# A per-pixel scale spread over the partitions by DMA instead of matmuls, with new order tables

**Profiler page.** How to read it: one execution, slowest core, us unless ns; L and a number is a source line. 1 busy time by engine, 2 the same in 40 slices (tenths; PEclk the granted TensorE clock), 3 DMA queues, 4 the chain that set the end, 5 groups by cost and what they waited for, 6 DMA issues and landing times.

```text
span 1782.6 us, 33048 instructions; the slowest of 8 cores (1752.5 to 1782.6 us)
## 1 busy us (share of the span) xinstructions
PE 1482.8 (83%) x13265; PEld 774.5 (43%) x13265; DVE 1449.2 (81%) x1485; ACT 1282.7 (72%) x1849; POOL 1110.7 (62%) x475
## 2 busy tenths in 40 slices
PE   0369999999998898999989999889759879847775
PEld 0244445445554454445544555445434333333332
DVE  5839877798898978988879889898938998869774
ACT  0028968798797897977979879788838766636553
POOL 2009867697697877977869769797807777640000
PEclk9569878899999999999999999999879999968887
DMA  9920110101101011011010110200078999956996
GB/s 301 324 83 21 58 48 25 60 25 48 60 25 60 25 60 48 29 56 48 38 59 25 48 58 27 60 24 25 25 200 228 261 258 263 253 135 126 184 185 132
DMA packets 119016, 179.13 MB, mean 100 GB/s; under 512 B 8400, under 2 KB 72016, under 8 KB 115536
## 3 DMA queue, kind: packets, MB, share of 16 engines
q1 hardware_dynamic: 118864, 177.03, 37.0%
HBM read 125.88 MB, written 51.12 MB: 99 GB/s over the span
## 4 chain that ended last, share of the span: by engine, by line
DVE 26%; PE 21%; ACT 21%; DMA 14%; issue 9%; POOL 4%; SPq 4%; ACTq 0%; POOLq 0%; DVEq 0%
DVE ps L1400 14%; PE ps L1052 11%; ACT arena L758 9%; DMA arena<-v_scratch 5%; DMA arena<-in_x 4%; POOL arena L652 4%; DMA x_scratch<-arena 4%; ACT arena L733 3%; DVE arena L1380 3%; ACT arena L782 2%; ACT ps L743 2%; PE ps L1308 2%; ACT arena L705 1%; SPq L550 1%; ACT arena L769 1%
## 5 line engine op out<-in xcount | busy, mean ns | idle before, releaser
L652 POOL TENSOR_TENSOR arena<-arena 128x1024 f32<-128x1024 f32 (+1 forms) x384 | 901.7, 2352 | 256.6 <-ACT arena L758 214.3
L1400 DVE SCALAR_TENSOR_TENSOR ps<-arena,dw,ps 128x1024 f32<-128x1024 f32 (+1 forms) x672 | 821.2, 1275 | 163.9 <-ACT ps L743 160.2
L1052 PE MATMUL ps<-arena 128*128 128x512 f32 x1728 | 838.0, 628 | 0.7 <-ACT arena L733 0.5
L758 ACT ACTIVATE arena<-arena,dw 128x1024 f32<-128x1024 f32 (+1 forms) x432 | 473.7, 1142 | 1.0 <-POOL arena L652 1.0
L1052 PEld LDWEIGHTS ps<-arena 128*128 128x128 f32 x1728 | 325.5, 200 | 335.6 <-issue 327.5
L733 ACT ACTIVATE arena<-ps,bias_u 128x512 f32<-128x512 f32 x288 | 197.0, 684 | 151.9 <-PE ps L1052 151.5
L1064 PEld LDWEIGHTS ps<-ident,arena 128*128 128x128 f32 x762 | 93.9, 145 | 138.6 <-issue 64.0
L1064 PE MATMUL ps<-ident,arena 128*128 128x128 f32 x762 | 120.6, 284 | 30.9 <-DVE arena L1380 19.7
L1308 PE MATMUL ps<-arena 128*26 128x128 f32 (+1 forms) x1536 | 117.4, 465 | 31.0 <-DVE arena L1646 29.8
L680 POOL TENSOR_TENSOR arena<-arena 128x1024 f32<-128x1024 f32 x32 | 76.2, 2382 | 100.7 <-ACT arena L886 56.3
L782 ACT ACTIVATE arena<-ps 128x512 f32<-128x512 f32 (+1 forms) x191 | 112.3, 590 | 28.6 <-PE ps L1064 28.4
(11 more groups left out here) (178 smaller groups left out, 1485.7 us busy)
## 6 DMA issues: line engine op xcount, KB each, us to landing
arena<-in_x SPq DMA_DIRECT2D x24, 1024.0 KB, 11.9
arena<-in_x SPq DMA_DIRECT2D x16, 1536.0 KB, 9.3
arena<-in_x SPq DMA_DIRECT2D x32, 768.0 KB, 10.9
v_scratch<-arena SPq DMA_DIRECT2D x45, 512.0 KB, 3.1
arena<-v_scratch SPq DMA_DIRECT2D x32, 576.0 KB, 12.7
arena<-x_scratch SPq DMA_DIRECT2D x95, 192.0 KB, 5.0
out<-arena SPq DMA_DIRECT2D x128, 78.0 KB
x_scratch<-arena SPq DMA_DIRECT2D x32, 256.0 KB, 8.0
```

What stands on the lines that cost most here:

```text
L652: nc.gpsimd.tensor_tensor(acc, acc if z > 1 else part(e - 1), part(e), ALU.add).then_inc(pool_step, 1)
L758: A(prod[:, slot, r0 * W:r1 * W].rearrange("p (r w) -> p r w", w=W), ubuf[:, m, r0 + dy:r1 + dy, dx:dx + W], ACT.Copy, scale=dw[:, m, 3 * ...
L1052: ins = mm(ps[:, 4 + t % 2, :], wc[:, k, P * m:P * (m + 1)], xin[:, odd, k, TILE * j:TILE * (j + 1)], start=(k == 0), stop=(k == G - 1))
L1400: V.scalar_tensor_tensor(out=dst if last else acc, in0=ubuf[:, m, r0 + dy:r1 + dy, dx:dx + W], scalar=dw[:, m, 3 * dy + dx:3 * dy + dx + 1 ...
```

**Old kernel.**

- time, median of 3 runs: 1780.02 us (1779.62 to 1786.82)
- the profiled execution: 1784.36 us, span 1782.6 us on core 1
- spans of the 8 cores: 1752.5 to 1782.6 us
- busy over the span: PE 83%, DVE 81%, ACT 72%, POOL 62%
- period of a block in the loop (774.5 to 846.9 us): 72.4 us
- granted TensorE clock, mean of core 1: 0.903

**Reference program.**

```python
x = x + attention_block(_gn(x), ...)       # layer 0: the change is in its first pass
x = x + dynamic_depthwise7x7(_gn(x), ...)  # layer 1

def attention_block(x, wq, wk, wv, dwq, dwk, dwv, scale, ln1_w, ln1_b, ln2_w, ln2_b):
    x_norm = _layernorm_c(x, ln1_w, ln1_b)      # mean and variance over the channels, for each pixel
    q = _dwconv3x3(_conv1x1(x_norm, wq), dwq)
    k = _dwconv3x3(_conv1x1(x_norm, wk), dwk)
    v = _dwconv3x3(_conv1x1(x_norm, wv), dwv)
    # q, k normalised over the pixels, 8 heads of 48 channels
    attn = softmax(einsum('bndl,bnel->bnde', q, k) * scale)
    return _layernorm_c(einsum('bnde,bnel->bndl', attn, v), ln2_w, ln2_b)
```

**Patch.**

`rstd` of blocks 1 to 15 is written to a small DRAM buffer by two DMAs and read back by two more, each of which gives every partition the same 512 values; `normalise` reads them from SBUF. Block 0 still uses the matmuls. The step tables of all engines are new.

```diff
--- before.py
+++ after.py
@@ -55,22 +55,21 @@
 
 
 
-CENTRE_AT = {3: 0, 6: 1, 9: 2, 12: 3, 15: 4}
-LATE_CENTRE_AT = {0: 5}
-YSQ_AT = {5: 0, 6: 1, 9: 2}
-STATS_AT = 11
-STATS_COPY_AT = 11
-VARIANCE_AT = (1, 3)
-INVERT_AT = (2, 3)
-NORMALISE_AT = {(4, 0): 0, (4, 2): 1}
-ROOT_AT = 13
-SPREAD_AT = (14, 15)
-TURN_AT = {7: 0, 8: 1, 9: 2, 12: 3, 13: 4, 16: 5, 17: 6}
-LATE_TURN_AT = {0: 7, 1: 8, 2: 9, 3: 10, 4: 11, 6: 12}
-SQUARE_AT = {3: 0, 8: 1, 13: 2, 17: 3}
-PROD_AT = {2: (0, 1, 2), 4: (3, 4), 5: (5,), 6: (6, 7), 7: (8,), 8: (9, 10), 9: (11, 12),
-           10: (13,), 11: (14,), 12: (15, 16, 17), 13: (18,), 14: (19, 20), 15: (21, 22)}
-LATE_PROD_AT = {0: (23, 24), 1: (25, 26)}
+CENTRE_AT = {5: 0, 7: 1, 10: 2, 13: 3, 16: 4}
+LATE_CENTRE_AT = {2: 5}
+YSQ_AT = {0: 0, 3: 1, 5: 2}
+STATS_AT = 7
+STATS_COPY_AT = 7
+VARIANCE_AT = (0, 7)
+INVERT_AT = (2, 0)
+NORMALISE_AT = {(3, 3): 0, (4, 0): 1}
+ROOT_AT = 14
+TURN_AT = {7: 0, 8: 1, 10: 2, 12: 3, 13: 4, 14: 5}
+LATE_TURN_AT = {0: 6, 1: 7, 2: 8, 3: 9, 5: 10, 6: 11, 7: 12}
+SQUARE_AT = {4: 0, 10: 1, 14: 2, 16: 3}
+PROD_AT = {2: (0, 1, 2), 3: (3, 4), 6: (5, 6), 7: (7, 8), 8: (9, 10, 11, 12), 10: (13, 14, 15), 11: (16,), 12:
+           (17,), 13: (18, 19), 15: (20,), 16: (21, 22), 17: (23, 24)}
+LATE_PROD_AT = {0: (25,), 1: (26,)}
 QUAD = 32
 
 T2 = HW // TILE
@@ -151,6 +150,7 @@
             return ctx.enter_context(nc.semaphore(name))
 
         v_dram = nc.dram_tensor("v_scratch", (C, HW), F32, kind="Internal").ap()
+        scale_dram = nc.dram_tensor("scale_scratch", (PX,), F32, kind="Internal").ap()
         x1_dram = nc.dram_tensor("x1_scratch", (CL, PADDED, W), F32, kind="Internal").ap()
 
         ps = ctx.enter_context(nc.psum_tensor("ps", [P, 8, 512], F32))
@@ -230,7 +230,7 @@
         accv, o = carve(o, G, PX)
         tail, o_tail_end = carve(o, M9, W)
         prod, o = carve(o, PROD_SLOTS, PX)
-        o += PX
+        scale, o = carve(o, HALVES, TILE)
         o_end_acc = o
         wc, o = carve(o, G, M9 * P)
         o_qkT = o
@@ -326,6 +326,8 @@
         rvar_ready = sem("rvar_ready")
         rstd_ready = sem("rstd_ready")
         bc_ready = sem("bc_ready")
+        scale_out = sem("scale_out")
+        scale_in = [sem(f"scale_in{j}") for j in range(HALVES)]
         xn_ready = [sem(f"xn_ready{j}") for j in range(HALVES)]
         u_ready = sem("u_ready")
         u_evicted = sem("u_evicted")
@@ -508,6 +510,17 @@
                 if i != 0:
                     store_chunk(i - 1, 2)
                 store_chunk(i, 0)
+                if i < NB - 1:
+
+                    sp.wait_ge(rstd_ready, i + 2)
+                    sp.wait_ge(xn_ready[HALVES - 1], i + 1)
+                    for h in range(HALVES):
+                        sp.dma_start(scale_dram[TILE * h:TILE * (h + 1)].rearrange("(r w) -> r w", w=W),
+                                     rstd2[QUAD * ROWS_T // RB * h:P:QUAD, 0]).then_inc(scale_out, 16)
+                    sp.wait_ge(scale_out, 16 * HALVES * (i + 1))
+                    for j in range(HALVES):
+                        sp.dma_start(scale[:, j], scale_dram[TILE * j:TILE * (j + 1)].unsqueeze(0).broadcast_to([P, TILE])
+                                     ).then_inc(scale_in[j], 16)
                 store_chunk(i, 1)
                 if i < NB - 2:
 
@@ -1122,11 +1135,6 @@
                         bank6_free()
                         stats(i + 1, 1 - odd)
                         bank6_by(stats_copied, i + 2)
-                    if t in SPREAD_AT and more:
-                        j = SPREAD_AT.index(t)
-                        bank6_free()
-                        spread(i + 1, j)
-                        bank6_by(xn_ready[j], i + 2)
                     if t in LATE_TURN_AT and i not in (0, 1):
                         late = LATE_TURN_AT[t]
                         if late < TURNS:
@@ -1374,10 +1382,13 @@
 
             def normalise(n, j):
 
-                dve.wait_ge(bc_ready, n * 2 + j + 1)
+                if n == 0:
+                    dve.wait_ge(bc_ready, j + 1)
+                else:
+                    dve.wait_ge(scale_in[j], 16 * n)
                 for g in range(G):
                     px = xin[:, n % 2, g, TILE * j:TILE * (j + 1)]
-                    ins = V.scalar_tensor_tensor(out=px, in0=px, scalar=gn_mean[:, g, 0:1], in1=ps[:, 6, :],
+                    ins = V.scalar_tensor_tensor(out=px, in0=px, scalar=gn_mean[:, g, 0:1], in1=scale[:, j] if n else ps[:, 6, :],
                                                  op0=ALU.subtract, op1=ALU.mult)
                 ins.then_inc(xn_ready[j], 1)
```

**Estimate beforehand.** No engine is full: waits between in-order queues set the period, TensorE nearest its limit. Blocks fall from 72.4 to about 69 us, 51 us over 15 blocks less 6 us drain: 1780 to 1735 us, range 1697 to 1779 us.

**Outcome.** The edit cost 2.5% of the run time.

The changed kernel takes 1822.82 us (median of 4 runs, 1818.73 to 1837.78) against 1782.34 us for the kernel before, measured beside it: 1.0247 times as long, with a 95% interval of 1.0204 to 1.0289. It is slower by about 40 us. Ratios and intervals here are taken from fast runs alone, without those that took longer at a lowered clock on one die or both, while a median covers all runs, so the two need not match exactly.

A forecast was written before the change was run, and what follows sets the result against it.

The forecast's parts named there:

- what comes in: Between the root and the normalise: a chain of two DMAs, 5 to 7 us in all, mostly hidden by the new tables.
- the chain of two DMAs: Between the root and the normalise: 2 to 3 us for each DMA, 5 to 7 us in all.
- 1 us for the first square of a block: The first square now comes at step 0, right when the x load lands; 1 us allowed for that.
- 7 us of VectorE's work behind the last block: VectorE finishes the last block some 7 us later, which the drain pays; 6 us of drain taken off the gain.
- VectorE's work at 63.0 us a block: In each main-loop block VectorE needs 63.0 us, so the period can't fall below about 64 us.
- the matmuls and the waits for the shared bank: On TensorE, spread matmuls 3.0, idle before them 3.8, transposes' wait 1.1 us a block: all goes, at most 7.9.
- the 3.4 I had counted: Main-loop block falls from 72.4 to about 69 us: 3.4 us times 15 blocks is 51 us.
- it would mostly fit behind the new tables: The DMA chain starts after ScalarE's step 14, VectorE's convolution moves later, so its 5 to 7 us should mostly fit.
- the strongest way to the other side: Scale lands about 4 us late for each block's normalise: loses 1 us a block, about 1800 us; slower by over 0.5%: 0.15.
- VectorE's convolution two tiles later: The new tables move VectorE's convolution work two tiles later, making room for the DMA chain.

**Why the prediction was wrong.**

I had forecast 1735 us, faster by 45 us; the kernel took 1823 us, slower by 40.

**The main cause.** The change moves the scale from PSUM to SBUF, so the normalise reads both of its tensors from SBUF, and most of them then wait for GpSimd's adds: 0.74 us became 2.06 us in the mean and 2.8 us in the median. With that operand alone put back into PSUM, and the DMAs and new order left as they are, the kernel took 1710 us instead of 1823; with GpSimd's adds cut short instead, and the operand still in SBUF, it took 1704 us in the one run made. The operand alone, put into the kernel before, made that 5% slower (1859 us). How much the operand costs depends on the new step tables as well, as told below.

**The step that failed** is the one that counted what comes in. The prediction named the chain of two DMAs, 1 us for the first square of a block and 7 us of VectorE's work behind the last block, and kept VectorE's work at 63.0 us a block. The diff shows that the third input of the normalise changes from PSUM to SBUF, and the profile before shows GpSimd busy 57.2 of 72.4 us of every block, with SBUF adds. That term, about 8 us a block (112.7 us of normalise for 56 of them, so 12.1 us for the six of a block, in place of 4.1), was missing. Over 15 blocks it is 120 us; putting the operand back won about 106 us, by the two ratios to the kernel before, 1.0247 and 0.9653, of some 1783 us.

In the Trainium skill, the page "SBUF — State Buffer", section "Who interferes with whom", says that VectorE has one SBUF read port of its own and one shared with GpSimd, and that "A DVE instruction with two SBUF inputs contends with a GpSimd instruction that reads SBUF". The traces agree: 0.74 us when GpSimd rests and a median of 747 ns when its adds are cut short, 2.78 us in a stretch of adds, 0.74 us with one input in PSUM, also in the middle of adds. The same page of the Trainium skill, in its section "SBUF: two separate sides", calls the pair an exclusive lock that the first to start holds for the whole instruction. Taken strictly, an add of 2.37 and a normalise of 0.69 us (three of them take 2.06) would alternate every 3.06 us; the trace has 2.78 us. So some 0.3 us of the two run side by side, and the measurement decides.

**What was right: the gain on TensorE.** I had put the matmuls and the waits for the shared bank at up to 7.9 us a block and expected the block at 69 us. With the operand in PSUM it took 67.8 us in the new order, and the kernel 0.9653 of the time before, a gain of some 62 us where I had forecast 45. The mechanism was real, and at 4.6 us a block (72.4 to 67.8) larger than the 3.4 I had counted; the new cost was larger still. The 6 to 7 us allowed for VectorE finishing later behind the last block were right too: from the start of the last group of normalises to the end of the span are 589.1 us (from 1230.14 us) where it was 582.8 (from 1199.77 us), 6 us more. The 1 us allowed for the first square, which comes earlier in the new tables, was not measured by itself.

**Right in size, wrong in its place, and not decisive: the DMA chain.** I had estimated 5 to 7 us, and it took 6.3, though as 1.54 us for the write and 4.18 for the read and not 2 to 3 each. That it would mostly fit behind the new tables was wrong: VectorE was ready 3.0 us after the root's end (767.98 less its idle time of 3.31, against 761.65 us), and waited 3.3 us a block, close to the 4 us I had named as the strongest way to the other side. I had read the tables as moving VectorE's convolution two tiles later; they move it by one tile for four of the six chunks, and they put the normalise earlier in VectorE's own order, before step 3 of chunk 3 in place of step 0 of chunk 4. With the old tables, and the operand in PSUM, VectorE waited for the scale 3.1 us in 700 us, against 35.5 with the new. But the chain isn't the main cause: without any DMA the kernel still took 1811 us, and with the operand in PSUM it was 3.5% faster than before in spite of that wait.

**What I did not foresee: the order.** The price of the contention depends on where the normalise meets GpSimd's adds. With the old step tables the second of its two groups falls into a pause of GpSimd and costs 2.06 us; with the new ones the second falls among adds (8.34 us) and the first partly (4.18 us). So the DMAs with the old tables took 1771 us (0.9984 of before, interval 0.9897 to 1.0071), and with the new tables 1823. With the operand in PSUM the two orders can't be told apart (1704 and 1710 us). So the loss of this change needs both the SBUF operand and the new tables: with the old tables the operand only ate up what the freed TensorE gave, and with the new ones it cost more than that.

**Left open.** The PSUM runs read VectorE's own accumulator, not the scale, so they show what the operand costs and not a way to have the scale there by DMA. Of the kernels that do the whole computation, none was measurably faster than the one before. Nor was it tried whether the new order with GpSimd's adds moved away from the normalise wins back its share.

**What to carry to other kernels.**

When a change moves an operand from PSUM to SBUF, cost the instruction again: check whether VectorE now reads two tensors from SBUF, and how busy GpSimd is with SBUF adds at that step. Do this again when the order of work changes, since the price depends on where the two meet. Read not the mean but the spread of one instruction's duration: here a group with a median of 2.8 us, whose fastest member took 0.74, was waiting for GpSimd while the profile counted it as busy. And a wait can give little back when it is taken away: here VectorE waited 3.3 us a block for the scale, and without that wait its start moved into GpSimd's way, and the block came down by 1 us.

**What the runs showed of the hardware.**

- A VectorE `scalar_tensor_tensor` on 128x512 float32 with both tensors in SBUF took about 0.74 us with GpSimd idle (0.69 us each in a row of three) and 2.78 us in a stretch of GpSimd adds of 128x1024; with one tensor in PSUM it took 739 to 746 ns in all 96 instances of the kernel before, also in the middle of such adds.
- GpSimd paid far less: its adds took 2.70 us each from start to start in that stretch, in place of 2.47; the mean duration over the loop went from 2.37 to 2.41 us.
- The time lost stands in the busy share of VectorE (86%), not in any wait that the profile lists for VectorE.
- A scale of 4 KB sent to DRAM and read back to all 128 partitions needed 6.3 us in one block, from the end of the producer, 1.54 us for the write and 4.18 us for the read of 2 times 256 KB, with one issue of 0.50 us ahead of them on the path.
